# Four graph layers on one core: degrees spread over partitions by transfers, two small fp32 uses of TensorE made products of high and low parts, engine lists rewritten

## The diff under test

The two transposes dT and ScalarE's copy of their result are gone. SyncE now writes the inverse degrees of a graph (256 numbers) to a tensor in DRAM and reads them back with one row repeated over 128 partitions. siT multiplies a repeated column of high parts, then of low parts, by an fp32r identity matrix. ss multiplies high and low parts of the squares' sum by a two-column matrix (0, 1) and adds them onto columns 256 and 257 of y, in the accumulation that y leaves open. VectorE gains the splits, and TensorE runs ss one tick's edge later, behind v. The lists of SyncE, GpSimd, ScalarE and VectorE are rewritten.

```diff
# SyncE
+            def degree_row(m):
+                sp.wait_ge(s["dinv"], m + 1)
+                with nc.allow_non_contiguous_dma(reason="one number per node"):
+                    sp.dma_start(deg_rows[m].rearrange("(t p) -> p t", p=P), deg_inv(m % G)).then_inc(row_out[m % 2], 16)
+
+            def degree_spread(m):
+                freed(sp, s["u"], m + 1 - G)
+                sp.wait_ge(row_out[m % 2], 16 * (m // 2 + 1))
+                sp.dma_start(w_bc[m % G][:, :], deg_rows[m].partition_broadcast(P)).then_inc(ld_row[m % 2], 16)
+
...
                 reload(k, load_xT, 0)
-                reload(k, load_A1, 3)
-                reload(k, load_A0, 2)
-                reload(k, load_x, 1)
+                reload(k, load_A3, 5)
+                reload(k, load_x, 0)
+                reload(k, load_A1, 2)
+                turn(k, degree_row, 2)
+                turn(k, degree_spread, 2)
                 turn(k, store, 7)
-                reload(k, load_A3, 4)
+                reload(k, load_A0, 0)
# GpSimd's list
                 run(xT_lo, 0)
-                run(rs4, 5)
-                run(aT_lo, 4)
-                run(w1_lo, 2)
-                run(rs0, 1)
-                run(r_lo, 3)
+                run(xb, 0)
                 run(rs1, 2)
                 run(rs2, 3)
                 run(x2_lo, 2)
                 run(yf_lo, 3)
-                run(xb, 0)
                 run(u_lo, 2)
                 run(T, 1)
+                run(pT, 0)
                 run(rs3, 3)
-                run(pT, 0)
                 run(T_lo, 1)
                 run(pT_lo, 0)
+                run(aT_lo, 3)
+                run(rs4, 4)
+                run(w1_lo, 1)
+                run(rs0, 0)
+                run(r_lo, 2)
# ScalarE
-            def wbc(g, at, loaded):
-                act.wait_ge(s["dT_ps"], at())
-                act.activation(w_bc[g][:, :], bank(0, 0)[:, 0], ACT.Copy).then_inc(s["wbc"], 1)
...
                 run(xT_hi, 0)
-                run(x3T_hi, 4)
-                run(HTb_step, 1)
-                run(r, 3)
-                run(w1_hi_step, 2)
-                run(sq, 3)
-                run(r_hi, 3)
+                run(ya_sb, 4)
                 run(G_hi_step, 1)
-                run(outp, 5)
                 run(x1, 1)
                 if k == 1:
                     layer3_high()
-                run(wbc, 1)
+                run(yb_hi, 4)
                 run(x1T_hi, 1)
-                run(ya_sb, 4)
-                run(yb_hi, 4)
-                run(x2, 2)
-                run(x2_hi, 2)
+                run(outp, 5)
                 if k == 0:
                     act.wait_ge(p_done, 4)
                 run(v_hi_step, 0)
+                run(x2, 2)
+                run(x2_hi, 2)
+                run(zs, 1)
                 run(yf_hi, 3)
-                run(zs, 1)
                 run(y2_hi, 1)
...
                 run(e1, 1)
-                run(aT_hi, 3)
                 run(eT, 0)
                 if k == 0:
                     layer2_high()
+                run(aT_hi, 3)
                 run(T_hi, 1)
                 run(y1_sb, 1)
+                run(pT_hi, 0)
                 run(x3, 3)
-                run(pT_hi, 0)
+                run(x3T_hi, 3)
+                run(r, 2)
+                run(HTb_step, 0)
+                run(w1_hi_step, 1)
+                run(sq, 2)
+                run(r_hi, 2)
# VectorE
             def scol(g, at, loaded):
                 dve.wait_ge(s["y2_ps"], at())
-                dve.tensor_copy(si_col(g), ps[1][:, :, D + 1])
+                dve.tensor_copy(si_hi[g][:, :], ps[1][:, :, D + 1]).then_inc(s["si_hi"], 1)
                 dve.tensor_scalar(sj_col(g), ps[1][:, :, D], e_const[:, 0:1], None, ALU.add)
-                dve.tensor_scalar(sj_fifth(g), ps[1][:, :, D], e_const[:, 0:1], 0.2, ALU.add, ALU.mult)\
-                    .then_inc(s["sjc"], 1)
+                dve.tensor_scalar(sj_fifth(g), ps[1][:, :, D], e_const[:, 0:1], 0.2, ALU.add, ALU.mult)
+                dve.wait_ge(s["si_hi"], at())
+                dve.tensor_tensor(si_lo[g][:, :], ps[1][:, :, D + 1], si_hi[g][:, :].bitcast(F32), ALU.subtract)\
+                    .then_inc(s["si_lo"], 1)
...
             def u(g, at, loaded):
                 dve.wait_ge(s["uT_ps"], at())
-                dve.wait_ge(s["wbc"], at())
+                dve.wait_ge(ld_row[g % 2], loaded())
...
+            def square_parts(g, at, loaded):
+                dve.wait_ge(s["sqs"], at())
+                freed(dve, s["ss_ps"], at(1))
+                dve.tensor_copy(S2h[:, :], S2s[:, :]).then_inc(s["sq_hi"], 1)
+                dve.wait_ge(s["sq_hi"], at())
+                dve.tensor_tensor(S2l[:, :], S2s[:, :], S2h[:, :].bitcast(F32), ALU.subtract).then_inc(s["sq_lo"], 1)
...
                 run(y2_lo, 1)
+                run(x2b, 2)
                 run(t_lo, 0)
...
                 run(y0_sb, 1)
+                run(stats4, 4)
                 run(binv_step, 0)
-                run(stats4, 4)
...
                 run(sqs, 2)
                 run(h1, 1)
+                run(square_parts, 2)
+                run(G_lo_step, 0)
                 run(dinv, 0)
-                run(G_lo_step, 0)
                 run(stats1, 1)
-                run(x2b, 2)
                 run(x1T_lo, 0)
# TensorE: v
                 pe.wait_ge(s["xT_hi"], at())
-                freed(pe, s["wbc"], at(1))
+                freed(pe, s["G_lo"], at(1))
+                freed(pe, s["dinv"], at(1))
# TensorE: dT is gone
-            def dT(g, at, loaded):
-                pe.wait_ge(s["G_lo"], at())
-                pe.wait_ge(s["dinv"], at())
-                for j in range(NT):
-                    last = pe.transpose(bank(0, 0)[:, 0, tl(j)], deg_inv(g)[:, j:j + 1].to_broadcast([P, P]), ident[:, :])
-                last.then_inc(s["dT_ps"], 1)
# TensorE: siT
-                pe.wait_ge(s["sjc"], at())
+                pe.wait_ge(s["si_lo"], at())
                 for j in range(NT):
-                    last = pe.transpose(ps[1][:, j, DY:DY + P], si_col(g)[:, j:j + 1].to_broadcast([P, P]), ident[:, :])
+                    for part in (si_hi, si_lo):
+                        last = pe.matmul(ps[1][:, j, DY:DY + P], part[g][:, j:j + 1].to_broadcast([P, P]), ident_r[:, :],
+                                         start=(part is si_hi), stop=(part is si_lo))
                 last.then_inc(s["siT_ps"], 1)
# TensorE: y and ss
-                low_terms(weighted(2), lhs, rhs, HT_, "lhs", per_bank=1).then_inc(s["y_ps"], 1)
+                low_terms(weighted(2), lhs, rhs, HT_, "lhs", per_bank=1, ends=False)
 
             def ss(g, at, loaded):
+                pe.wait_ge(s["sq_lo"], at())
                 for i in range(NT):
-                    last = pe.matmul(ps[2][:, i, D + 1:DY], S2s[1][:, tl(i)], ones[:, 0:1], start=True, stop=True)
+                    for part in (S2h, S2l):
+                        last = pe.matmul(ps[2][:, i, D:DY], part[:, tl(i)], second[:, :], start=False, stop=(part is S2l))
                 last.then_inc(s["ss_ps"], 1)
# TensorE's list
                 run(v, 0)
+                run(ss, 3)
...
                 run(gram, 0)
                 run(y, 2)
-                run(dT, 0)
                 run(x1T, 0)
-                run(ss, 2)
```

More of the change, by code:

```diff
@@ L68, in build_graph_stack @@
         ones = sb("ones", [P, P])
+        ident_r = sb("ident_r", [P, P], F32R)
+        si_hi, si_lo = [[sb(f"si_{part}{g}", [P, NT], F32R) for g in range(G)] for part in ("hi", "lo")]
         bv_bc = sb("bv_bc", [P, D])
@@ L79, in build_graph_stack @@
         eps_col = sb("eps_col", [P, 2])
+        second = sb("second", [P, 2], F32R)
         xT, x, A0 = two("xT", [P, DT, N]), two("x", [P, NT, D]), two("A0", [P, NT, N])
@@ L101, in build_graph_stack @@
         U2, R2, S2 = sb("U2", [P, DT, N]), sb("R2", [P, HT_, N]), sb("S2", [P, 2, N])
-        S2s, YF2, Z2 = [sb(f"S2s{q}", [P, N]) for q in range(2)], sb("YF2", [P, NT, D]), sb("Z2", [P, NT, D])
+        S2s, YF2, Z2 = sb("S2s", [P, N]), sb("YF2", [P, NT, D]), sb("Z2", [P, NT, D])
+        S2h, S2l = sb("S2h", [P, N], F32R), sb("S2l", [P, N], F32R)
         X3, A3 = sb("X3", [P, NT, D]), two("A3", [P, NT, N])
@@ L144, in sj_col @@
             return sm[g][:, 112:114]
-        def si_col(g):
-            return sm[g][:, 114:116]
         def c_col(g):
@@ L190, in build_graph_stack @@
             [sem(f"{name}_{q}") for q in range(2)] for name in ("ld_xT", "ld_x", "ld_A0", "ld_A1", "ld_A3", "stored")]
+        row_out, ld_row = [[sem(f"{name}_{q}") for q in range(2)] for name in ("row_out", "ld_row")]
         names = """xT_hi xT_lo xb v_ps ccol v_hi v_lo t_ps t_hi t_lo sT_ps eT pT pT_hi pT_lo pv_ps inv0 z0
             st0 mv0 ve0 rs0 nb0 x1
-            HT bsafe brec b_hi b_h b_lo HTw HTb_hi HTb G_ps G_hi G_lo dsafe drec dinv dT_ps wbc
-            x1T_ps x1T_hi x1T_lo y2_ps sjc siT_ps zs lk y2_hi y2_lo e1 T T_hi T_lo y10_ps y1 y0
```

(37 more changed lines are left out.)

## What the kernel has to compute

```python
x = layernorm(x + L0(x, adj))   # weight = adj*exp(q k^T), rows normalised, times value
x = layernorm(x + L1(x, adj))   # graph attention, K = 3 hops
x = layernorm(x + L2(x, adj))   # hypergraph convolution, twice, with a layer norm between
x = layernorm(x + L3(x, adj))   # relu(cat[x, adj x / deg] W^T)

# L1: sj and si are one number per node each
e = leaky_relu(sj[:, None, :] + si[:, :, None] + ab[0], negative_slope=0.2)
alpha = A * exp(e)
transition = alpha / (sum(alpha, -1) + 1e-12)

# L2: H = (adj != 0), w = first row of adj
Dn = 1 / (H @ w)            # 0 where the degree is 0
Be = 1 / H.sum(axis=1)
conv(x, W) = Dn * (H @ (Be * (H^T @ (x @ W^T)))) + b
h = relu(conv(x, W1));  h = layer_norm(h, gamma, beta)   # mean and variance over 512 features
y = conv(h, W2) + x
```

## The kernel as it stood

| | |
|---|---|
| median of 3 runs | 993.7 us (993.33 to 997.63) |
| the profiled execution's own time | 995.82 us |
| its span | 994.0 us |
| TensorE matmuls busy | 940.9 us (95%) |
| TensorE weight loads busy | 896.6 us (90%) |
| VectorE busy | 788.1 us (79%) |
| ScalarE busy | 700.7 us (70%) |
| GpSimd busy | 676.9 us (68%) |
| mean granted TensorE clock | 0.979 |
| mean DMA rate | 56 GB/s |

### Profiler output for the unedited kernel

How to read it: one execution, slowest core, us unless ns; L and a number is a source line. 1 busy time by engine, 2 the same in 40 slices (tenths; PEclk the granted TensorE clock), 3 DMA queues, 4 the chain that set the end, 5 groups by cost and what they waited for, 6 DMA issues and landing times.

```text
span 994.0 us, 20477 instructions
## 1 busy us (share of the span) xinstructions
PE 940.9 (95%) x6968; PEld 896.6 (90%) x6968; DVE 788.1 (79%) x2967; ACT 700.7 (70%) x1447; POOL 676.9 (68%) x713
## 2 busy tenths in 40 slices
PE   6679999999999999999999999999999999999973
PEld 5568999999999999999999999999999999999862
DVE  3656788888888888888888888888888888888753
ACT  2256678777777787777777877777778777777631
POOL 1245787777777877777778777777777777777641
PEclk9799999999999999999999999999999999999996
DMA  8111111121221111222221112222211022110000
GB/s 248 33 43 54 54 44 42 45 65 65 65 64 58 50 51 36 65 64 65 65 65 44 53 35 65 65 64 65 65 44 58 30 65 86 54 34 22 22 11 22
DMA packets 59096, 55.72 MB, mean 56 GB/s; under 512 B 6384, under 2 KB 58608, under 8 KB 58992
## 3 DMA queue, kind: packets, MB, share of 16 engines
q1 hardware_dynamic: 58992, 54.42, 17.8%
HBM read 46.02 MB, written 8.39 MB: 55 GB/s over the span
## 4 chain that ended last, share of the span: by engine, by line
PE 91%; DVE 4%; ACT 2%; POOL 1%; issue 1%; DMA 0%; SPq 0%; ACTq 0%; POOLq 0%; DVEq 0%
PE ps L1022 45%; PE ps L1029 23%; PE ps L1011 13%; PE ps L1126 3%; PE ps L1112 1%; PE ps L1107 1%; PE ps L1035 1%; PE ps L1213 1%; PE ps L1120 1%; PE ps L1153 1%; POOL RL L330 0%; DMA cols<-in_bkey 0%; DVE sm L738 0%; DVE wk_lo L704 0%; DVE Y L753 0%
## 5 line engine op out<-in xcount | busy, mean ns | idle before, releaser
L334 POOL TENSOR_TENSOR sm<-sm,minus_half 128x2 f32<-128x2 f32 x128 | 100.6, 786 | 113.3 <-DVE sm L749 111.9
L1022 PE MATMUL ps<-Y,RB 128*128 128x258 f32 x768 | 112.0, 289 | 7.9 <-DVE Y L753 4.6
L437 ACT ACTIVATE X<-Z,sm 128x256 f32<-128x256 f32 x192 | 104.5, 596 | 16.5 <-DVE Z L955 10.5
L1022 PEld LDWEIGHTS ps<-Y,RB 128*128 128x128 f32 x768 | 99.5, 192 | 9.1 <-DVE Y L753 5.2
L738 DVE BATCH_NORM_STATS2 sm<-Z 128x6 f32<-128x256 f32 x256 | 95.8, 416 | 2.3
L330 POOL TENSOR_TENSOR RB<-E,RB 128x512 fp32r<-128x512 f32 x64 | 82.8, 1294 | 6.4 <-ACT RB L432 6.2
L1011 PE MATMUL ps<-wk_hi,RA 128*128 128x512 f32 x256 | 85.6, 396 | 0.2 <-DVE Y L753 0.2
L330 POOL TENSOR_TENSOR RL<-R,RH 128x1024 fp32r<-128x1024 f32 x32 | 76.7, 2396 | 3.0 <-ACT RH L432 3.0
L432 ACT ACTIVATE Y<-ps 128x512 fp32r<-128x512 f32 x96 | 57.4, 598 | 26.2 <-DVE K L848 26.2
L1022 PE MATMUL ps<-RA,RB 128*128 128x256 f32 x512 | 71.6, 282 | 4.3 <-ACT RB L465 3.1
L330 POOL TENSOR_TENSOR RB<-U,RB 128x512 fp32r<-128x512 f32 x32 | 41.6, 1301 | 49.3 <-ACT RB L432 49.3
(11 more groups left out here) (196 smaller groups left out, 3261.5 us busy)
## 6 DMA issues: line engine op xcount, KB each, us to landing
A<-in_adjT SPq DMA_DIRECT2D x96, 256.0 KB, 3.2
xT<-in_xT SPq DMA_DIRECT2D x32, 256.0 KB, 2.7
x<-in_x SPq DMA_DIRECT2D x32, 256.0 KB, 3.1
out_x<-O SPq DMA_DIRECT2D x32, 256.0 KB, 2.2
st_w<-in_W2T SPq DMA_DIRECT2D x1, 512.0 KB, 5.8
st_w<-in_W1T SPq DMA_DIRECT2D x1, 512.0 KB, 6.0
R<-in_bk SPq DMA_DIRECT2D x1, 384.0 KB, 6.0
R<-in_Wkey SPq DMA_DIRECT2D x1, 256.0 KB, 2.9
```

What stands on the lines that cost most here:

```text
L334: pool.tensor_tensor(rstd(l, g), veps(l, g), minus_half[:, :], ALU.pow).then_inc(s["rs" + l], 1)
L437: last = act.activation(dst[:, t, :], src[:, t, :], ACT.Identity, bias=nbias(l, g)[:, t:t + 1], scale=rstd(l, g)[:, t:t + 1])
L1022: pe.matmul(out, lhs(i, k, a), rhs(i, k, b), start=(i % per_bank == 0 and k == 0 and m == 0), stop=False)
```

## Expected

The prediction took TensorE to bound the kernel, so that only its own instructions count in the middle. It summed 993.7 - 1.5 (middle) - 1.5 (start) + 1 (later yb_lo) to about 992 us, range 985 to 1005.

## On the chip

New time over old: 1.1352, so slower.

The changed kernel takes 1131.0 us (median; 1123.54 to 1136.76) against 995.66 us for the kernel before: ratio 1.1352, 95% interval 1.131 to 1.1394. It is 135 us slower, where 992 us had been forecast.

A forecast was written before the change was run, and what follows sets the result against it.

The forecast's parts named there:

- leave the middle alone, since each has most of a tick of slack: Middle of the kernel: the degree transfers and the rewritten lists were to cost nothing there.
- 0 to 2 us for VectorE: Start of ag: squares' sum after v makes VectorE reach yb_lo later; allowance of 0 to 2 us more.
- 0.34 to 0.44 us forecast: Middle, row numbers: four 128-column fp32r products replace two transposes at 0.22 us; 3.8 to 7.0 us more in all.
- 0.34 us forecast: Middle, squares' sum: two fp32 products become four fp32r products, still four passes of 85 ns, so unchanged per graph.
- the strongest rival: Narrow fp32r products at a quarter column rate: 23 us more against 7.0 saved, near 1008 us; chance of slower 0.24.
- 1.5 us, as forecast: Start: x1T's transposes go ahead of the waits for the Gram matrix's low part, saving 1 to 2 us.
- The middle, forecast to give 0 to 3.2 us back: TensorE's instructions over 32 graphs: 7.0 us removed, 3.8 to 7.0 us added for the row numbers.
- the dropped transposes: Middle: removing the two transposes that spread the degrees saves 0.22 us per graph, 7.0 us in all.

## Looking back

### Why the prediction was wrong

**The main cause.** The changed kernel is 135 us slower (1131.0 us, ratio 1.1352), and 111 us of that come from one load. SyncE issues layer 3's adjacency behind the write of the degrees to DRAM, a write of 256 single numbers that takes about 8 us, so in the tick looked at the load is issued 9.8 us after the degrees are ready and lands 7.0 us after that. ScalarE wants it 12.2 us after the degrees, works its list in order and stands still for 4.4 us, 29 times, 127.4 us in all. TensorE then waits for x3 in front of its transposes, 91.1 us in all. With that load one turn earlier, a single number changed, the kernel took 1020.7 us (ratio 1.0233). The forecast had said that the transfers "leave the middle alone, since each has most of a tick of slack". That step failed: the spread row itself comes early enough (the trace has no wait of VectorE for it), but layer 3's adjacency, whose load stands behind the transfer in SyncE's list, does not, and the slack of what stands behind was not counted load by load. The rewritten list had also spent most of this load's slack before any transfer: it was issued 39.7 us before its use in the kernel before, and 13.0 us before it with the changed lists and both transfers moved to ScalarE's list, where it was still in time.

**It closes a loop.** The late load delays ScalarE, hence TensorE, hence the Gram matrix and the next degrees, behind which the next load stands. So the lateness costs in every tick. In most ticks the granted clock adds to it: behind a stop of TensorE of 2.8 us it was 0.63, a mean of the two levels of 2.4 and 1.2 GHz,

```profile
574.90:578.30 3.40, 3.14 (x17) 3.14 (x18) 2.34 (x19) 2.65 (x8) 2.88 (x4) 0.63 0.00 0
```

and the three groups of products behind the transposes took 1.63, 0.86 and 1.42 us, where they took 0.96, 0.49 and 0.95 us a tick earlier, behind a stop of 2.5 us and at a granted clock of 1.00, so 1.5 us more:

```profile
542.90:546.10 3.20, 2.98 (x25) 2.98 (x26) 2.92 (x22) 2.45 (x7) 2.85 (x4) 1.00 0.03 5
```

Between 140 and 1010 us TensorE stopped 27 times for 1.7 us or more, and the products right behind the stop ran at a granted clock of 0.52 to 0.70 in 19 of these and of 1.00 in the other 8. At 1.5 us each that is some 28 us of the 111, an estimate.

**What holds the load.** Both SyncE's wait for the write and the write itself. With the read of the row moved behind the load, the load went out 2.0 us after the degrees and landed 13.5 us later, so 15.5 us after the degrees in place of 16.8 us; the kernel took 1079.1 us, and ScalarE still waited 68.9 us. Nor is it only the shared queue: with the row written from ScalarE's queue, and the loads issued within 2 us of it from SyncE's, the load still came 11.9 us after its issue (1033.2 us, 34.4 us of waiting). With both transfers on ScalarE's queue and the load issued ahead of the write it took 1016.1 us, and ScalarE didn't wait for the load. So loads that run beside the write come late on either queue. The share that the order within a queue has isn't settled. Nor is the read of the spread row needed for it: with the transposes of the degrees back in place of both transfers the kernel took 1047.5 us, and with an unused write and SyncE's wait for it added to that 1074.6 us, with 62.3 us of waiting for the load.

**The second step that failed: VectorE's time.** The other 2.3% (1.0233) is VectorE's. The forecast priced only the products that TensorE gets and loses, and allowed 0 to 2 us for VectorE. The split of the squares' sum is two operations, and the second, S2l, takes 1.40 us in all but the last three graphs, where no GpSimd operation runs beside it and it takes 0.42 to 0.43 us. The timelines of GpSimd and VectorE, with the load one turn earlier, show with what it coincides:

```profile
531.40 1.35 POOL L346 TENSOR_TENSOR RA<-xT,RA 128x512 fp32r<-128x512 f32 x1
```
```profile
531.63 1.40 DVE L927 TENSOR_TENSOR S2l<-S2s,S2h 128x256 fp32r<-128x256 f32 x1
532.96 0.68 DVE L768 TENSOR_TENSOR GB<-ps,GB 128x512 fp32r<-128x512 f32 x1
```

S2l starts 0.23 us into GpSimd's operation and ends 0.28 us after its end. The Trainium skill, "SBUF — State Buffer", section "SBUF: two separate sides", says that VectorE and GpSimd share a pair of ports as an exclusive lock, which a VectorE operation with two inputs in SBUF also needs, so that the later one blocks; this trace agrees, with 1.40 us for 0.42 us. G_lo (the low part of the Gram matrix) and the degrees come that much later, and TensorE waits 0.32 us per graph in front of v (layer 0's value product), behind which its first products also start slower. The forecast's 0 to 2 us stood for a later yb_lo (a low part that layer 3 needs); there the waits were 4.6 us before and 4.6 us with the sum whole, so the cost came in another place. Moving the split behind the degrees gave 6 us only (ratio 1.0169), since x1T_lo then came late for y2. With the squares' sum multiplied whole, which drops the split and leaves TensorE's part at 0.34 us, the rest was gone: 996.0 us, ratio 1.0012 (0.9996 to 1.0027). In the kernel of 1047.5 us, with the transposes of the degrees back but VectorE's split kept, TensorE waited 0.76 us per graph for the degrees, since the transposes that don't need them then stood behind them.

**What was right, and a third term that missed.** Four narrow fp32r products took 0.40 to 0.41 us for the row numbers (0.34 to 0.44 us forecast) and 0.34 us for the squares' sum (0.34 us forecast), so the strongest rival, products at a quarter of the rate and 1008 us, didn't happen. At the start v of the second graph begins at 43.10 us where it began at 44.44 us, and that of the third at 67.20 where it began at 68.74 us: 1.5 us, as forecast. The middle, forecast to give 0 to 3.2 us back, does not: with the load early and the squares' sum whole a tick lasts 28.47 us where it lasted 28.33 us, some 4.5 us more over 32 graphs. The row numbers take 0.17 us more and the dropped transposes give 0.22 us back, but wide products start slower behind narrow ones: with ss moved, v takes 0.96 us in place of 1.06 and y2 behind ss 1.08 in place of 0.95, the products behind y2 take 1.02 in place of 0.96, and those behind the row numbers 1.00 in place of 0.95 us. That is 0.09 us of the 0.14. In that kernel the first graphs run 3.7 us earlier than before (the third x1T starts at 91.83 in place of 95.50 us), so the two nearly cancel, and by TensorE's own instructions the whole is about even, as the 1.0012 with both other causes removed says. The forecast was a sum over one engine; the change took away what kept that engine busy throughout.

### What to carry to other kernels

A transfer put into an engine's list has to be priced for what stands behind it: list for each later load when it is issued, when it lands and when an in-order engine wants it, and see whether the new transfer's own condition comes late in the tick. A write of single 4-byte numbers isn't small in time, and it slows the loads beside it. An engine that is busy for 85% of the time isn't free where its result is wanted: count its new operations up to the next thing that the busy engine waits for, at the duration that they have beside GpSimd's.

### What the runs showed of the hardware

- A write of 256 numbers of 4 bytes (128 partitions, two each) to DRAM took 7.5 to 10.8 us from issue to SyncE's going on; in the kernel with the unused write it took 8.1 to 10.3 us. The last of the 256 KB loads issued in those microseconds came 11.9 us (write on another queue) and 13.5 us (same queue) after its issue in the ticks shown, and 10 to 15 us in all ticks in which ScalarE waited for it; the last of the same four loads issued after the write came after 7.0 us, and 3.2 us is the median of such loads in the kernel before.
- Narrow fp32r products: with 128 or with 2 columns they follow each other every 0.11 us, like the passes with 256 columns at 0.12 us. At these widths the columns hardly counted.
- A stop of TensorE of 2.5 us left the granted clock at 1.00, one of 2.8 us in the next tick was followed by 0.63. The length of the stop alone doesn't decide: in the same trace one of 2.8 us (to 942.77 us) left it at 1.00, and one of 2.1 us (to 909.27 us) was followed by 0.65.
- The first 258-column product behind narrow ones (two columns, one column, or the transposes with 128) starts its successor 0.20 us later in place of 0.12 us.
- A VectorE subtraction of two 128x256 operands in SBUF took 1.40 us beside a GpSimd operation that had started 0.23 us before it, and 0.42 us without one.
